# Layer 1's cross-attention scored on mean-subtracted rows, with the inverse root applied to maxima and exponentials

### Which function is being tuned?

```python
def _layernorm(x, axis=-1, eps=1e-05):
    m = jnp.mean(x, axis=axis, keepdims=True)
    v = jnp.var(x, axis=axis, keepdims=True)
    return (x - m) / jnp.sqrt(v + eps)

def _L1_xattn_ref(x, context, Wq, Wk, Wv, Wo, bo):
    ...
    q = (x @ Wq).reshape(B, Sq, h, d).transpose(0, 2, 1, 3)
    k = (context @ Wk).reshape(B, -1, h, d).transpose(0, 2, 1, 3)
    v = (context @ Wv).reshape(B, -1, h, d).transpose(0, 2, 1, 3)
    scores = jnp.einsum('bhid,bhjd->bhij', q, k) * scale
    attn = jax.nn.softmax(scores, axis=-1)
    out = jnp.einsum('bhij,bhjd->bhid', attn, v)
    out = out.transpose(0, 2, 1, 3).reshape(B, Sq, h * d)
    return out @ Wo + bo

    ...
    x = _layernorm(x + _L1_attn_ref(...), axis=-1)
    x = _layernorm(x + _L1_xattn_ref(...), axis=-1)
    x = _layernorm(x + _L1_ffn_ref(...), axis=-1)
```

### What was edited?

`x4` is now the row less its mean, without the root. The maxima are taken of the unscaled scores and multiplied by the root in an instruction of their own, and the exponentials take the root as their scale. GpSimd multiplies `x4` by the root into `xb4` before it adds the bias row. The second slot's row is made before the first slot's maxima, its turn stands between the two scoring halves of slot 0 on TensorE, and its copy ahead of the first exponentials on ScalarE.

```diff
--- before.py
+++ after.py
@@ -2248,10 +2248,10 @@
             @staticmethod
             def exponentials(act, s, i):
                 part, cols, h = pieces(s)[i]
-                act.wait_ge(sem["max"], s * 2 + i + 1)
+                act.wait_ge(sem["max"], 2 * (s * 2 + i + 1))
                 for k in range(HB):
                     ins = nc.scalar.activation(pr[:, s, (h + k) * CTX:(h + k + 1) * CTX], part[:, k * CTX:(k + 1) * CTX],
-                                               ACT.Exp, bias=mx[:, s, h + k:h + k + 1])
+                                               ACT.Exp, bias=mx[:, s, h + k:h + k + 1], scale=rstd[:, AN, s, :])
                 ins.then_inc(sem["exp"], 1)
 
             @staticmethod
@@ -2307,7 +2307,7 @@
 
         def residual(dve, s, k, made, of, base, base_s):
             dve.wait_ge(made, s + 1)
-            dve.wait_ge(base_s, s + 1)
+            dve.wait_ge(base_s, 2 * (s + 1))
             nc.vector.tensor_tensor(r[:, k, s, :], of[s], base[:, s, :], ALU.add).then_inc(res[k], 1)
             norm_stats(dve, k, s)
 
@@ -2352,8 +2352,10 @@
                 norm_stats(dve, AN, s)
 
             @staticmethod
-            def norm_attention(dve, s):
-                norm(dve, AN, s, x4)
+            def less_mean_attention(dve, s):
+
+                dve.wait_ge(var[AN], s + 1)
+                nc.vector.tensor_scalar(x4[:, s, :], r[:, AN, s, :], mv[:, AN, s, 0:1], None, ALU.subtract).then_inc(normed[AN], 1)
 
             @staticmethod
             def soft_scores(dve, s, i):
@@ -2362,6 +2364,9 @@
                 dve.wait_ge(sem["scores"], s * 2 + i + 1)
                 nc.vector.tensor_reduce(mx[:, s, h:h + HB], part.rearrange("p (h j) -> p h j", j=CTX), AX.X, ALU.max,
                                         negate=True).then_inc(sem["max"], 1)
+                dve.wait_ge(rstd_s[AN], s + 1)
+                dve.wait_ge(sem["max"], 2 * (s * 2 + i) + 1)
+                nc.vector.tensor_scalar(mx[:, s, h:h + HB], mx[:, s, h:h + HB], rstd[:, AN, s, :], None, ALU.mult).then_inc(sem["max"], 1)
 
             @staticmethod
             def soft_sum(dve, s, i):
@@ -2394,11 +2399,6 @@
             def norm_forward(dve, s):
                 norm(dve, YN, s, y)
 
-        def add_row(pool, s, k, to, of, row, done):
-
-            pool.wait_ge(normed[k], s + 1)
-            nc.gpsimd.tensor_tensor(to[:, s, :], of[:, s, :], keep.rows[:, row, :], ALU.add).then_inc(done, 1)
-
         class Pool:
 
             @staticmethod
@@ -2414,7 +2414,12 @@
 
             @staticmethod
             def add_row_attention(pool, s):
-                add_row(pool, s, AN, xb4, x4, 2, sem["xb4"])
+
+                pool.wait_ge(normed[AN], s + 1)
+                pool.wait_ge(rstd_s[AN], s + 1)
+                nc.gpsimd.tensor_scalar(xb4[:, s, :], x4[:, s, :], rstd[:, AN, s, :], None, ALU.mult).then_inc(sem["xb4"], 1)
+                pool.wait_ge(sem["xb4"], 2 * s + 1)
+                nc.gpsimd.tensor_tensor(xb4[:, s, :], xb4[:, s, :], keep.rows[:, 2, :], ALU.add).then_inc(sem["xb4"], 1)
 
 
         self.store, self.tensor, self.scalar, self.vector, self.pool = Store, Tensor, Scalar, Vector, Pool
@@ -2449,8 +2454,8 @@
         step.weigh_values(pe, 1, 0)
         step.turn_x4(pe, 0)
         step.score(pe, 0, 0)
+        step.turn_x4(pe, 1)
         step.score(pe, 0, 1)
-        step.turn_x4(pe, 1)
         step.score(pe, 1, 0)
         step.score(pe, 1, 1)
         step.turn_probs(pe, 0)
@@ -2474,8 +2479,8 @@
         step.exponential_keys(act, 1)
         step.turned_keys(act, 1)
         step.turned_x4(act, 0)
+        step.turned_x4(act, 1)
         step.exponentials(act, 0, 0)
-        step.turned_x4(act, 1)
         step.exponentials(act, 0, 1)
         step.exponentials(act, 1, 0)
         step.turned_probs(act, 0)
@@ -2491,10 +2496,10 @@
         step.queries(dve)
         step.masked(dve, 2)
         step.residual_attention(dve, 0)
-        step.norm_attention(dve, 0)
+        step.less_mean_attention(dve, 0)
         step.residual_attention(dve, 1)
+        step.less_mean_attention(dve, 1)
         step.soft_scores(dve, 0, 0)
-        step.norm_attention(dve, 1)
         step.soft_scores(dve, 0, 1)
         step.soft_sum(dve, 0, 0)
         step.soft_sum(dve, 0, 1)
```

### What did one profiled run look like?

The page is one execution under the profiler, slowest core; times in us unless marked ns, Lnnn a source line. Parts: engine busy times, 40 slices in busy tenths (PEclk is TensorE's granted clock), DMA queues, the critical chain, the costliest instruction groups (busy, mean ns, idle before and its releaser), DMA issues.

```text
span 412.0 us, 7763 instructions; the slowest of 8 cores (409.0 to 412.0 us)
## 1 busy us (share of the span) xinstructions
PE 393.9 (96%) x2866; PEld 289.5 (70%) x2866; DVE 294.6 (72%) x770; ACT 247.5 (60%) x601; POOL 103.0 (25%) x177
## 2 busy tenths in 40 slices
PE   7979999999999999999999999999999999999984
PEld 5845757566666565655767879888988988777763
DVE  3576779778777888877673555778887888786274
ACT  4244577575875667567765455666867856467251
POOL 1105101012010200001930143244347346211032
PEclk9999999999999999999999999999999999999999
DMA  7961000031000000054610300000000032000100
GB/s 177 289 220 53 1 2 2 0 91 28 2 0 2 2 0 2 14 142 135 225 27 0 104 1 27 0 28 0 2 1 2 0 78 109 2 0 26 36 2 26
DMA packets 8342, 19.13 MB, mean 46 GB/s; under 512 B 1970, under 2 KB 3504, under 8 KB 7664
## 3 DMA queue, kind: packets, MB, share of 16 engines
q1 hardware_dynamic: 8304, 18.63, 15.9%
HBM read 17.73 MB, written 0.26 MB: 44 GB/s over the span
## 4 chain that ended last, share of the span: by engine, by line
PE 80%; DVE 7%; ACT 5%; DMA 3%; SPq 2%; issue 2%; POOL 1%; POOLq 0%; DVEq 0%
PE a_ps_o L865 15%; PE a_ps_s L770 15%; PE a_ps_s L843 12%; PE t_ps_w L1469 7%; PE t_ps_a L265 6%; PE t_ps_c L1491 5%; DMA k_ident<-in_ident 3%; SPq L742 2%; PE a_ps_s L325 2%; PE t_ps_c L1537 2%; PE t_ps_w L1478 2%; ACT a_probs L964 1%; PE t_ps_h L1517 1%; PE l_ps L2142 1%; PE l_ps L2216 1%
## 5 line engine op out<-in xcount | busy, mean ns | idle before, releaser
L964 ACT ACTIVATE a_probs<-a_probs,a_negmax 128x1024 f32<-128x1024 f32 (+7 forms) x128 | 97.9, 766 | 64.3 <-DVE a_negmax L1024 63.6
L1024 DVE CUSTOM_DVE_ANT_0 a_probs<-a_ps_s,a_hide 128x1024 f32<-128x1024 f32 (+7 forms) x128 | 88.7, 753 | 11.6 <-PE a_ps_s L843 11.4
L865 PE MATMUL a_ps_o<-a_probs,a_v_s 128*32 128x512 f32 (+3 forms) x768 | 70.8, 491 | 0.6 <-DVE a_v_s L1038 0.6
L843 PE MATMUL a_ps_s<-a_qs,a_ks 64*128 64x512 f32 (+3 forms) x576 | 59.4, 351 | 1.0 <-DVE a_negmax L1024 0.5
L843 PEld LDWEIGHTS a_ps_s<-a_qs,a_ks 64*128 64x128 f32 x576 | 46.4, 185 | 19.5 <-issue 14.6
L865 PEld LDWEIGHTS a_ps_o<-a_probs,a_v_s 128*32 128x32 f32 x768 | 20.2, 109 | 31.7 <-issue 27.2
L1660 ACT ACTIVATE t_pr<-t_ps_w,t_mx 128x78 f32<-128x78 f32 x128 | 28.6, 374 | 5.8 <-DVE t_mx L1786 5.7
L265 PE MATMUL t_ps_a<-k_wc,t_heads 128*128 128x256 f32 x128 | 30.2, 381 | 0.0
L1491 PE MATMUL t_ps_c<-k_vw,t_pt 128*128 128x256 f32 (+1 forms) x120 | 26.9, 379 | 0.0
L1979 POOL TENSOR_TENSOR t_pr<-t_pr,t_rsm 128x624 f32<-128x624 f32 x16 | 19.3, 1228 | 27.8 <-DVE t_rsm L1796 27.8
L265 PEld LDWEIGHTS t_ps_a<-k_wc,t_heads 128*128 128x128 f32 x128 | 23.7, 190 | 2.6
(11 more groups left out here) (258 smaller groups left out, 804.8 us busy)
## 6 DMA issues: line engine op xcount, KB each, us to landing
x_wkv<-in_wkv SPq DMA_DIRECT2D x3, 768.0 KB, 7.0
a_w<-in_a_w SPq DMA_DIRECT2D x8, 256.0 KB, 8.4
x_wkv<-in_w_t SPq DMA_DIRECT2D x2, 1024.0 KB, 13.4
a_xt<-in_xt SPq DMA_DIRECT2D x4, 256.0 KB, 5.5
a_wv<-in_a_wv SPq DMA_DIRECT2D x4, 256.0 KB, 7.8
x_wq_t<-in_wq_t SPq DMA_DIRECT2D x1, 1024.0 KB, 6.2
x_wout<-in_wout SPq DMA_DIRECT2D x1, 1024.0 KB, 9.8
k_wc<-in_wc SPq DMA_DIRECT2D x1, 1024.0 KB, 12.9
```

The source lines that it names most:

```text
L843: mm = pe.matmul(ps_s[:, h, at:at + hi - lo], ks[rows, m % 2, a, keys], qs[m % 2][rows, b, lo:hi], start=(a, b) == (0, 0), stop=a == 1)
L865: mm = pe.matmul(ps_o[rows, lo:hi], v_s[:, i % 2, k, rows], probs[:, i % 2, c // 2, at:at + hi - lo], start=j == 0, stop=last)
L964: nc.scalar.activation(probs[:, i % 2, h, lo:lo + n], probs[:, i % 2, h, lo:lo + n], ACT.Exp, bias=negmax[:, m % 2, j, h:h + 1], scale=-1. ...
L1024: nc.vector.tensor_tensor_reduce(probs[:, i % 2, h, lo:lo + n], ps_s[:, h, lo:lo + n], hide[:, 0:n], -DH ** -0.5, 3.4e38, ALU.add, ALU.min ...
```

### What were the times without the change?

| | |
|---|---|
| time of the kernel, median of three | 413.13 us |
| the profiled execution's own time | 413.8 us |
| its span on the slowest core; all cores | 412.0 us; 409.0 to 412.0 us |
| TensorE (PE) busy | 393.9 us, 96% |
| VectorE (DVE) busy | 294.6 us, 72% |
| ScalarE (ACT) busy | 247.5 us, 60% |
| GpSimd (POOL) busy | 103.0 us, 25% |
| PE share of the chain that ended last | 80% |
| first instruction of the changed functions (subtracting norm of slot 0) | 390.59 us from the start |

### What happened to the run time?

Change in run time: +0.50%.

The changed kernel takes 415.47 us (median of nine runs, the kernel before 413.13 us): ratio 1.0050, 95% interval 1.0031 to 1.0069, so it is about 2.1 us slower.

A forecast was written before the change was run, and what follows sets the result against it. A chain through all engines, not one engine's work, was taken to bound the kernel; 0.87 us gained at its head was mostly spent again, leaving -0.1 us: 413.0 us, no measurable change, range 412.0 to 413.9 us.

The forecast's parts named there:

- (turned probabilities, output, forward part) is unchanged: Behind slot 0's normalisations and slot 1's exponentials: everything after was taken as unchanged, adding nothing to the sum of -0.1 us.
- The sum: Whole changed chain: the forecast's total of -0.1 us, at most -0.87 us if the later links were free.
- the multiply of the maxima: Between each half's maxima and exponentials: a new multiply of four maxima, sized at 0.20 us by the nearest row.
- The gain at the head: VectorE no longer waits 0.93 us for GpSimd's root; slot 0's turn, copy and first scores come about 0.87 us earlier.
- a gain of 0.1 us: Slot 1's exponentials start 0.31 - 0.20 = 0.1 us earlier; GpSimd's normalisations for slot 0 also end 0.1 us earlier.
- the forecast rival: GpSimd's multiplies at 1.4 us each make slot 0's probabilities 0.8 us late: 414.0 us; chance of over 0.3% slower 0.07.

### Why was the prediction wrong?

**The outcome and its cause.** The forecast was no measurable change, 413.0 us; the kernel takes 415.47 us, ratio 1.0050 (1.0031 to 1.0069). The main cause is TensorE's clock. The second slot's row is now made before the first slot's maxima and turned between the first slot's two scoring halves, so TensorE scores the second slot right behind the first and is done at 394.15 us on the slowest core; from 394 to 398 us it is busy for 1.45 us, and the granted clock falls from 1.00 to 0.50 (2.4 to 1.2 GHz), on six of eight cores. Slot 0's output product behind it takes 3.86 to 4.60 us instead of 2.40. With eleven transposes that nothing reads put into that stretch the kernel took 413.68 us, ratio 1.0009 (0.9992 to 1.0027), and with the second slot's scores merely held back by a wait 413.72 us, ratio 1.0014 (0.9996 to 1.0032): in both the product took 2.40 us on every core of the profile. That is some 1.5 to 1.7 us of the 2.1 us lost, each ratio being good to about 0.2%.

**The step that failed: everything behind the first slot's normalised probabilities "(turned probabilities, output, forward part) is unchanged".** The prediction followed when each result was ready and took every TensorE duration from the trace before. It did not look at how the stretch between the scores and the output product would empty. The same ten instructions behind it took 2.40 us or up to 4.60 us.

**A term left out: the scale operand of the exponentials.** The sum had no term for it. Four exponentials took 1.34 us with the root as scale, 0.97 us without. In the kernel before this operand alone lengthened the changed stretch (from the sixteen value products ahead of it to the forward product behind it) from 18.15 to 19.30 us; in the changed kernel it costs 0.73 us of it (18.96 against 18.23). The Trainium skill ("ScalarE: Activation LUTs", What ACT_TABLE_LOAD costs) says that each per-partition pointer operand adds about 93 ns to an activation; the trace agrees, with 0.37 us over four.

**A term too small: the multiply of the maxima.** It was put at 0.20 us per half by a multiply of one column. The multiply of four columns takes 0.23 to 0.33 us, and from the end of the second slot's first maxima to its exponentials 0.48 us pass, against 0.03 us before: the real price is 0.45 us.

**The gain at the head came, and was spent where the forecast said.** The subtraction starts 0.90 us earlier, counted from the residual's start (forecast 0.87), and the first exponentials 0.53 us earlier (forecast 0.6). With the scale operand left out, the whole stretch is 18.23 us against 18.15: where a gain of 0.1 us was forecast, the multiply's true price makes a loss of 0.08 us. That miss alone would have stayed within "no measurable change".

**GpSimd, the forecast rival, was no cost.** By the forecast it slowed the kernel only if its row multiply took 1.4 us. It takes 0.93 us and the add 0.72 us, as forecast, and slot 0's probabilities are normalised 8.89 us behind the residual's start, against 8.93 us before.

**Sum.** On cores whose clock stays up the changed stretch is 0.81 us longer: 0.73 us for the scale operand and 0.08 us for the rest. Where the clock falls, another 1.4 to 2.6 us come on top. At least three of eight cores had a mean clock of 0.995 or less in every execution compared, so that the slowest core pays for it (38 of 64 cores in all, against 7 of 208 in the kernel before, measured later). The kernel's loss of 2.1 us is not simply the sum of path and clock, because the cores reach the stretch up to 2 us apart (383.43 to 385.43 us) and the slowest core is not always the one that the clock costs most.

### What carries over to other kernels?

When work is moved earlier on TensorE, look at the place that it leaves: write down TensorE's busy time in the new order, stretch by stretch, and where it becomes thin ahead of a run of matmuls, price that run at half the clock as well. Work that has slack is better left spread over a stretch where TensorE only waits; a wait that holds it back left the changed stretch as long as it was (18.96 us) and gained 1.5 us. A per-row factor moved into an activation's scale is not free where the activations are short and many, and a tiny instruction between two engines costs its handover besides its duration.

### What did the hardware show that was not expected?

Cores 0 and 2 of the changed kernel ran the same instructions at the same times to 0.01 us for the last 12 us up to slot 0's output product, and then parted (timelines, TensorE alone, core 0 first):

```profile
393.69 0.44 PE L2207 MATMUL l_ps<-k_ident,l_pr 128*128 128x128 f32 x2 [0.80 <-POOL l_pr L2319]
394.67 0.55 PE L2207 MATMUL l_ps<-k_ident,l_pr 128*128 128x128 f32 x3 [0.54 <-POOL l_pr L2319]
396.42 4.06 PE L2216 MATMUL l_ps<-x_vw,l_pt 128*128 128x256 f32 x10 [1.20 <-ACT l_pt L2264]
```

```profile
393.69 0.44 PE L2207 MATMUL l_ps<-k_ident,l_pr 128*128 128x128 f32 x2 [0.79 <-POOL l_pr L2319]
394.66 0.55 PE L2207 MATMUL l_ps<-k_ident,l_pr 128*128 128x128 f32 x3 [0.54 <-POOL l_pr L2319]
396.41 2.40 PE L2216 MATMUL l_ps<-x_vw,l_pt 128*128 128x256 f32 x10 [1.20 <-ACT l_pt L2264]
```

So the fall is not settled by a core's own order of work alone: a thin stretch makes it likely, and the slowest core of eight then pays it in nearly every execution. The Trainium skill ("TensorE: Matmul & The Clock Gate", Part 1) says that the gate's watch over TensorE's activity runs freely and does not start with the kernel, which would part two such cores; these rows agree with it, but no run here shows the gate's phase itself.

The clock fell with the product not yet or only just begun (on core 5 between 396 and 397, the product starting at 397.68; on core 0 at about 397, the product starting at 396.42). On core 5 it stayed at 0.50 until about 403, although TensorE worked without a break from 397.68 on. The thin stretch's price is therefore paid by the matmuls behind it.
